# A decoder layer: two neighbouring tokens in each partition, neighbours copied within SBUF, candidates innermost, normalisations on ScalarE, a new order of steps

### What does this kernel compute?

```python
x = layernorm(x + local_attn(x))       # |i - j| <= 2, or i == 0, or j == 0; scores below 0 are gated out
x = layernorm(x + xattn(x, ctx_512))   # causal self-attention plus cross-attention to 64 tokens
x = layernorm(x + ffn(x))              # silu(gate) * up, hidden 384
```

### What was edited?

Tokens lie as 2 * p + t, so a partition holds two neighbouring tokens. Their keys and values are written to slots 4 and 5 of a window `kv_win`; two copies from SBUF to SBUF bring the two tokens of the partition before into slots 2 and 3 and of the partition after into slots 6 and 7. Token 0's key and value, computed once for all elements at the start (`start.kv0`), come from DRAM into slots 1 and 8. Slots 0 and 9 hold the sum of values. The local tiles (`lsc`, `lneg`, `lexp`, `lgated`, `prod2`) have the candidates innermost, seven wide. The normalisation becomes an activation with bias and scale on ScalarE, for which GpSimd computes -mean * rstd. The order strings of all engines are new.

```diff
@@ order of steps (SyncE whole, of the others the first line)
-    "-16:k_in -22:load_x -16:v_in -13:parts_out -17:kv_out -13:parts_in -12:shift_in -6:store -17:load_ctx",
+    "2:parts_in -2:row0_in -6:load_x -2:spread 8:store 3:shift_in -1:load_ctx 1:parts_out",
 PE_ORDER = [
-    "3:attend.1 3:attend.2 2:early.3 6:x2t 4:tail.self0 -12:start.u 2:late.3 3:attend.3 2:early.4 3:attend.4",
...
+    "5:up.0 4:pv.self3 2:early.1 3:attend.0 2:late.1 -34:start.c 3:attend.1 4:tail.self0 -43:start.u 3:attend.2",
...
 DVE_ORDER = [
-    "-3:start.bp 1:early.0 1:late.0 6:hid.2 -2:mix.0 4:moments2 1:late.1 1:early.1 -1:res1 6:res3 -2:mix.1",
...
+    "-1:total 2:early.0 2:late.0 5:ga.0 -1:none 0:ctxn 5:hid.0 -1:den 2:late.1 2:early.1 4:tail.self0 2:late.2",
...
@@ SyncE
-            def kv_out(k):
+            def spread(k):
                 sp.wait_ge(l_emptied, got("kv", k))
-                for dram, c in ((k_dram, 0), (v_dram, E)):
-                    sp.dma_start(dram[k, PAD:PAD + S, :].rearrange("(t p) e -> p t e", p=P),
-                                 kv_sb[:, k % 2, :, c:c + E]).then_inc(kv_written[k % 2], 16)
...
+                win, own = kv_win[:, k % KVBUF, :, :].rearrange("p s c -> p (s c)"), slice(4 * 2 * E, 6 * 2 * E)
+                done = kv_spread[k % KVBUF]
+                sp.dma_start(win[1:P, 2 * 2 * E:4 * 2 * E], win[0:P - 1, own]).then_inc(done, 16)
+                sp.dma_start(win[0:P - 1, 6 * 2 * E:8 * 2 * E], win[1:P, own]).then_inc(done, 16)
@@ ScalarE
+            def normalise(k, which, res, dst, done):
+                act.wait_ge(rstd_ready[which], 2 * (k + 1))
+                for t in range(NT):
+                    last = A(dst[:, t, :], res[:, t, :], ACT.Identity, bias=shifted[which][:, t:t + 1], scale=rstd[which][:, t:t + 1])
+                last.then_inc(done, 1)
@@ VectorE
-                V.tensor_reduce(lsc[:, 0:CAND, t * H:(t + 1) * H], prod[:, t, :, :, :], X, ALU.add).then_inc(lsc_ready, 1)
+                V.tensor_reduce(lsc[:, t, :, 1 - t:CAND + 1 - t].rearrange("p h c -> p c h"), prod[:, t, :, :, :], X, ALU.add).then_inc(lsc_ready, 1)
...
                 V.tensor_reduce(ctxr[:, t * H:(t + 1) * H, :].rearrange("p h d -> p (h d)"),
-                                prod2[:, t, :, :].rearrange("p c e -> p e c"), X, ALU.add).then_inc(ctxr_ready, 1)
+                                prod2[:, t, :, :, :].rearrange("p h d c -> p (h d) c"), X, ALU.add).then_inc(ctxr_ready, 1)
...
-            def normalise(k, which, res, dst, done):
-                dve.wait_ge(rstd_ready[which], k + 1)
-                for t in range(NT):
-                    last = V.tensor_scalar(dst[:, t, :], res[:, t, :], mv[which][:, t, 0:1], rstd[which][:, t:t + 1],
-                                           ALU.subtract, ALU.mult)
-                last.then_inc(done, 1)
@@ GpSimd
             def mixes(k, t):
-                pool.wait_ge(v_shifted, 48 * (k + 1))
                 pool.wait_ge(none_ready, k + 1)
                 if k >= 1:
                     pool.wait_ge(ctxr_ready, 2 * k - 1 + t)
-                TT(prod2[:, t, :, :].rearrange("p c (h d) -> p c h d", d=D),
-                   v_sh[:, t, :, :].rearrange("p c (h d) -> p c h d", d=D),
-                   lgated[:, :, t * H:(t + 1) * H].unsqueeze(3).broadcast_to([P, CAND + 1, H, D]), ALU.mult).then_inc(prod2_ready, 1)
+                first = 0 if t == 0 else FIRST[t]
+                values = kv_win[:, k % KVBUF, first:first + CAND + 1, E:2 * E]
+                TT(prod2[:, t, :, :, :].rearrange("p h d c -> p c h d"), values.rearrange("p c (h d) -> p c h d", d=D),
+                   lgated[:, t, :, :].rearrange("p h c -> p c h").unsqueeze(3).broadcast_to([P, CAND + 1, H, D]), ALU.mult
+                   ).then_inc(prod2_ready, 1)
...
                 TT(veps[which][:, :], mv[which][:, :, 1], small[:, 0:2], ALU.add).then_inc(veps_ready[which], 1)
-                pool.wait_ge(veps_ready[which], k + 1)
+                TT(negmean[which][:, :], mv[which][:, :, 0], small[:, 4:6], ALU.mult).then_inc(veps_ready[which], 1)
+                pool.wait_ge(veps_ready[which], 2 * k + 1)
                 TT(rstd[which][:, :], veps[which][:, :], small[:, 2:4], ALU.pow).then_inc(rstd_ready[which], 1)
+                pool.wait_ge(rstd_ready[which], 2 * k + 1)
+                TT(shifted[which][:, :], negmean[which][:, :], rstd[which][:, :], ALU.mult).then_inc(rstd_ready[which], 1)
```

More of the change, by code:

```diff
@@ L24 @@
 HPAD = 32
-PAD = WIN // 2
+KVBUF = 2
+SLOTS = WIN + 5
+FIRST = (1, 3)
+BELOW = -1e-30
 SP_ORDER = [
-    "-16:k_in -22:load_x -16:v_in -13:parts_out -17:kv_out -13:parts_in -12:shift_in -6:store -17:load_ctx",
+    "2:parts_in -2:row0_in -6:load_x -2:spread 8:store 3:shift_in -1:load_ctx 1:parts_out",
 ]
 PE_ORDER = [
[7 rows of a table removed]
[7 rows of a table added]
 ]
 ACT_ORDER = [
[5 rows of a table removed]
[6 rows of a table added]
 ]
 DVE_ORDER = [
[6 rows of a table removed]
[6 rows of a table added]
 ]
 POOL_ORDER = [
-    "-4:products.0 3:rstd.2 1:mask.0 1:mask.1 1:mask.2 -4:products.1 1:mask.3 1:mask.4 2:tail.y 1:mask.5",
-    "-2:rstd.1 1:mask.6 5:rstd.3 1:mask.7 1:mask.8 1:mask.9 1:mask.10 1:mask.11 -4:mixes.0 1:mask.12 1:mask.13",
-    "-4:mixes.1 -2:rest 1:mask.14 1:mask.15 -2:lo",
+    "3:mask.13 3:mask.14 3:mask.15 -3:products.0 0:rest 2:mask.0 0:lo 2:mask.1 2:mask.2 2:mask.3 -2:mixes.0",
+    "5:rstd.3 2:mask.4 2:mask.5 3:tail.y -2:mixes.1 -1:rstd.1 2:mask.6 2:mask.7 2:mask.8 -3:products.1 2:mask.9",
+    "3:rstd.2 2:mask.10 2:mask.11 2:mask.12",
 ]
@@ L69 @@
     "v": [f"pv.{u}" for u in PV_UNITS] + ["tail.self0", "tail.cross", "tail.self1", "tail.y", "tail.proj"],
-    "t": ["start.q0", "start.u", "start.c", "start.bp", "x2t", "up.0", "up.1", "up.2", "down"],
+    "t": ["start.q0", "start.u", "start.c", "start.kv0", "start.bp", "x2t", "up.0", "up.1", "up.2", "down"],
 }
@@ L111, in decoder_layer @@
     BIAS = 5 * E
-    PADS = 9
+    PADS = 12
     parts_dram = nc.dram_tensor("parts_dram", [P, TERMS, COLS], bf16).ap()
-    k_dram = nc.dram_tensor("k_dram", [B, S + 2 * PAD, E], f32).ap()
-    v_dram = nc.dram_tensor("v_dram", [B, S + 2 * PAD, E], f32).ap()
+    kv0_dram = nc.dram_tensor("kv0_dram", [B, 2 * E], f32).ap()
     turns = bank_turns(PE_ORDER)
@@ L152, in decoder_layer @@
         ones = sb("ones", [P, P])
-        small = sb("small", [P, 4])
+        small = sb("small", [P, 6])
         bv_both = sb("bv_both", [P, 1])
@@ L162, in decoder_layer @@
         ctxt_sb = sb("ctxt_sb", [CC, CBUF, 2 * SC])
-        kv_sb = sb("kv_sb", [P, 2, NT, 2 * E])
+        kv_win = sb("kv_win", [P, KVBUF, SLOTS, 2 * E])
         q_sb = sb("q_sb", [P, NT, E])
-        k_sh = sb("k_sh", [P, NT, CAND, E])
-        v_sh = sb("v_sh", [P, NT, CAND + 1, E])
         prod = sb("prod", [P, NT, CAND, H, D + 1])
-        lsc = sb("lsc", [P, CAND + 1, NT * H])
+        lsc = sb("lsc", [P, NT, H, CAND + 1])
         lmax = sb("lmax", [P, NT * H])
-        lneg = sb("lneg", [P, CAND, NT * H])
-        lexp = sb("lexp", [P, CAND, NT * H])
-        lgated = sb("lgated", [P, CAND + 1, NT * H])
+        lneg = sb("lneg", [P, NT, H, CAND + 1])
+        lexp = sb("lexp", [P, NT, H, CAND + 1])
+        lgated = sb("lgated", [P, NT, H, CAND + 1])
         lsum = sb("lsum", [P, NT * H])
@@ L175, in decoder_layer @@
         lrec = sb("lrec", [P, NT * H])
-        prod2 = sb("prod2", [P, NT, CAND + 1, E])
+        prod2 = sb("prod2", [P, NT, H, D, CAND + 1])
         ctxr = sb("ctxr", [P, NT * H, D])
@@ L186, in decoder_layer @@
         q0t = sb("q0t", [P, B])
-        q0_heads = sb("q0_heads", [P, B, HPAD])
         u_sb = sb("u_sb", [P, B, HPAD])
@@ L241, in decoder_layer, with none_slot @@
         rstd = [sb(f"rstd{i}", [P, NT]) for i in range(3)]
+        negmean = [sb(f"negmean{i}", [P, NT]) for i in range(3)]
+        shifted = [sb(f"shifted{i}", [P, NT]) for i in range(3)]
         wgu_int = th[:, :, :].rearrange("p c t -> p (c t)").bitcast(i32)
         wd_int = hid[:, :, :].rearrange("p c t -> p (c t)")[:, 0:3 * E].bitcast(i32)
+        q0_heads = y_t[:, 0:2, :].rearrange("p g q -> p (g q)").rearrange("p (b h) -> p b h", h=HPAD)
+        kv0 = yt[0:B, :]
         bias_f32, bias_rest = full[:, 0:BIAS], rest[:, 0:BIAS]
         bias_parts = parts[:, :, 0:BIAS]
-        cand_bias = prod2[:, 0, 0:2, :].rearrange("p c e -> p (c e)")[:, 0:CAND * NT * H]
+        cand_bias = prod2[:, 0, :, :, :].rearrange("p h d c -> p (h d c)")[:, 0:CAND * NT * H]
+        def none_slot(tile):
+            return bass.AP(tile[:, :, :, :].tensor, 0, [[NT * H * (CAND + 1), P], [H * (CAND + 1) + CAND, NT], [CAND + 1, H]])
         bank_l = ps("bank_l")
@@ L268, in decoder_layer @@
         pads_set, zeros_set = sem("pads_set"), sem("zeros_set")
-        pads_written = sem("pads_written")
         stacks_set = sem("stacks_set")
@@ L278, in decoder_layer @@
         ctx_loaded = [sem(f"ctx_loaded{i}") for i in range(CBUF)]
-        kv_written = [sem("kv_written0"), sem("kv_written1")]
```

(136 more changed lines are left out.)

20 lines of the change are left out of this document (removed), and 33 rows, old and new, of tables (ACT_ORDER, DVE_ORDER, PE_ORDER).

### What did one profiled run look like?

How to read it: one execution, slowest core, us unless ns; L and a number is a source line. 1 busy time by engine, 2 the same in 40 slices (tenths; PEclk the granted TensorE clock), 3 DMA queues, 4 the chain that set the end, 5 groups by cost and what they waited for, 6 DMA issues and landing times.

```text
span 612.1 us, 12093 instructions
## 1 busy us (share of the span) xinstructions
PE 483.1 (79%) x4146; PEld 342.3 (56%) x4146; DVE 458.8 (75%) x1104; ACT 311.8 (51%) x776; POOL 317.7 (52%) x468
## 2 busy tenths in 40 slices
PE   1602473779799799989898979898989999899654
PEld 0502352545466566757576757676767767665433
DVE  5206845868588859899989899999999778764533
ACT  1201141227376737676666666666657667576110
POOL 0006563537477645957575757676865446254101
PEclk9855655859799969999989999999999999999966
DMA  6775459577695948576575666686738366200000
GB/s 183 197 190 159 151 159 199 170 140 201 110 218 157 195 128 179 183 129 209 85 220 84 218 93 210 101 231 113 188 52 167 98 97 135 45 20 12 9 9 17
DMA packets 112472, 83.56 MB, mean 137 GB/s; under 512 B 23548, under 2 KB 103708, under 8 KB 112412
## 3 DMA queue, kind: packets, MB, share of 16 engines
q1 hardware_dynamic: 112412, 82.80, 57.2%
HBM read 55.45 MB, written 26.80 MB: 134 GB/s over the span
## 4 chain that ended last, share of the span: by engine, by line
PE 30%; DVE 23%; DMA 14%; SPq 7%; issue 6%; POOL 4%; ACT 4%; DVEq 0%; POOLq 0%; ACTq 0%
DMA kc_st<-parts_dram 9%; DMA parts_dram<-parts 5%; DVE rmax L1059 4%; PE bank_t L686 3%; DVE rmax L1052 3%; PE bank_v L622 3%; DVE lsc L924 3%; DVE o_sb L1028 2%; POOL parts L1198 2%; POOL rest L1194 2%; PE bank_t L678 2%; PE bank_m L568 2%; PE bank_t L679 1%; ACT parts L712 1%; PE bank_p L551 1%
## 5 line engine op out<-in xcount | busy, mean ns | idle before, releaser
L820 ACT ACTIVATE p_self<-bank_s 128x384 f32<-128x384 f32 x256 | 118.5, 489 | 16.8 <-PE bank_s L604 12.4
L1059 DVE TENSOR_REDUCE rmax<-bank_m 128x8 f32<-128x512 f32 x128 | 87.3, 682 | 41.7 <-PE bank_m L583 41.7
L1204 POOL TENSOR_SCALAR_AFFINE_SELECT p_self<-p_self 128x256 f32<-128x256 f32 x256 | 98.6, 407 | 29.4 <-ACT p_self L820 28.4
L1052 DVE TENSOR_REDUCE rmax<-bank_m 128x2 f32<-128x512 f32 x128 | 87.1, 681 | 7.0 <-PE bank_m L569 6.9
L1182 POOL TENSOR_TENSOR prod<-v_sh,lgated 128x896 f32<-128x896 f32 x32 | 56.0, 1756 | 67.8 <-issue 45.7
L1173 POOL TENSOR_TENSOR prod<-k_sh,q_sb 128x768 f32<-128x768 f32 x32 | 57.9, 1815 | 53.2 <-DMA k_sh<-k_dram 51.4
L603 PE MATMUL bank_s<-q_st,k_st 100*128 100x256 bf16 x256 | 62.8, 276 | 1.0 <-ACT p_self L820 0.6
L568 PE MATMUL bank_m<-k_st,q_st 96*128 96x512 bf16 x128 | 51.3, 401 | 12.8 <-DVE shift_t L1082 9.3
L712 ACT ACTIVATE y_t<-bank_v 128x256 f32<-128x256 f32 x96 | 36.5, 381 | 47.2 <-PE bank_v L626 36.9
L580 PE MATMUL bank_m<-k_st,q_st 96*128 96x256 bf16 x128 | 36.5, 285 | 26.8 <-DMA kc_st<-parts_dram 21.4
L972 DVE TENSOR_REDUCE ctxr<-prod 128x128 f32<-128x896 f32 x32 | 54.6, 1705 | 3.5 <-POOL prod L1182 3.5
(11 more groups left out here) (174 smaller groups left out, 1182.1 us busy)
## 6 DMA issues: line engine op xcount, KB each, us to landing
q_st<-parts_dram SPq DMA_DIRECT2D x32, 384.0 KB, 6.4
k_sh<-k_dram SPq DMA_DIRECT2D x32, 320.0 KB, 3.3
v_sh<-v_dram SPq DMA_DIRECT2D x32, 320.0 KB, 3.8
parts_dram<-parts SPq DMA_DIRECT2D x16, 384.0 KB, 3.2
k_st<-parts_dram SPq DMA_DIRECT2D x32, 192.0 KB, 5.8
parts_dram<-parts SPq DMA_DIRECT2D x16, 256.0 KB, 3.4
parts_dram<-parts SPq DMA_DIRECT2D x16, 240.0 KB, 3.4
parts_dram<-parts SPq DMA_DIRECT2D x16, 160.0 KB, 3.2
```

The lines of the kernel that those rows point to most:

```text
L820: A(p_self[:, (4 * g + r) % RING, :], bank_s[u % 2][:, 0:3 * P], ACT.Exp, scale=SCALE).then_inc(s_emptied[u % 2], 1)
L1052: V.tensor_reduce(rmax[:, :, pair, 1], bank_m[0][:, :].rearrange("p (v k) -> p v k", v=2), X, ALU.max).then_inc(m_emptied[0], 1)
L1059: V.tensor_reduce(rmax[:, :, pair, 2:6].rearrange("p j s -> p s j"), bank_m[1][:, :].rearrange("p (s j k) -> p s j k", j=2, k=SC), X, ALU. ...
L1204: nc.gpsimd.affine_select(out=diag, in_=diag, compare_op=ALU.is_ge, fill=0.0, base=0, pattern=[[0, 2], [1, P]], channel_multiplier=-1).the ...
```

### How fast was the old version?

| | |
|---|---|
| time, median of 3 | 615.75 us (614.99 to 618.07) |
| the profiled execution's own time | 613.8 us |
| its span | 612.1 us |
| busy PE / DVE / ACT / POOL | 483.1 / 458.8 / 311.8 / 317.7 us |
| DMA moved | 83.56 MB in 112472 packets |

### What happened to the run time?

Change in run time: +35.3%.

The kernel became slower by a third: 834.38 us median (831.7 to 836.1, four runs) against 616.86 us of the kernel before, ratio 1.3528, 95% interval 1.347 to 1.3586.

A forecast was written before the change was run, and what follows sets the result against it. From 250 us VectorE was taken as the bound (169.2 of 180 us busy), TensorE right behind (164.0). 616 - 17 (those rounds) - 10 (DMA trips) - 7 (one round less in ramp or drain) = 582 us, range 556 to 608.

The forecast's parts named there:

- The neighbour traffic falls from 1792 KB to about 764 KB a batch element: First rounds: less neighbour traffic should shorten the DMA trips by 1.5 us in each of seven rounds, 10 us.
- the trip of the bf16 parts to DRAM and back: In the chain between 70 and 250 us, with a landing of 7.07 us; expected 1.5 us shorter in seven rounds.
- GpSimd's strided product doubling: GpSimd's mixing product (1742 ns) writes with a stride; if doubled, 3.5 us more a round, ending near 630 us; slower: 0.09.
- VectorE's relief: From 250 us on, VectorE's work falls by about 4.6 us a round through moved normalisations and faster reductions.
- The reduction over the candidates: VectorE's reduction of the mixed values: from 1713 ns to an estimated 1.07 us, 1.3 us less a round for two.
- The normalisations: Taken from VectorE, 3.3 us a round; ScalarE takes about 2 us a round and has room.
- TensorE would be the next bound: From 250 us on, TensorE's 164.0 busy us in 6.2 rounds leave only 2.6 us a round to gain.
- the 17 of the prediction's sum: The gain of 2.6 us a round, left by TensorE, over seven rounds from 250 us on, put at 17 us.

### Why was the prediction wrong?

The prediction was 582 us (556 to 608), faster with a chance of 0.87; the kernel took 834.4 us. The cause is the shape of the two new copies, which bring a partition its neighbours' keys and values within SBUF. Each moves 127 partitions, and a transfer of 127 rows is carried by one DMA engine out of sixteen: its packets of 2048 bytes ran one after another, 84 ns each, and the pair took 24 us to land. Issued as 112 and 15 rows, the same copies landed in 5.8 us and the kernel took 568.8 us, 7.7% less than before; the shape of 127 rows put into one load of the kernel before cost that kernel 110 us (616.9 to 727.3).

The Trainium skill's page "DMA: Bandwidth & Descriptors" states the rule in its section "Why a DMA increments its semaphore by 16 and not by 1": the number of engines is the largest number up to 16 that divides the slowest dimension of both sides, "127 partitions or a `[1, 1]` scalar → 1". The traces agree: on average 1.0 packet was in flight with 127 rows, 3.9 with each copy issued as 124 rows and 3.

Step by step:

- "The neighbour traffic falls from 1792 KB to about 764 KB a batch element, which should shorten the DMA trips": this is the step that failed. The bytes did fall (83.56 to 66.67 MB in all), but time was taken from the bytes: the landing of the two new copies, and the wait for it, were put at nothing without a reason. The loads replaced took 3.3 and 3.8 us; the copies with fewer bytes took 24. With the copies split, the trip of the bf16 parts to DRAM and back, from which 10 us were to come, got shorter only in part: the largest way out took 2.6 us against 3.2 before and the keys' way back 5.0 against 5.8, but the queries' way back took 6.7 against 6.4.
- The one way to a loss that the prediction priced was GpSimd's strided product doubling, with an end near 630 us. The product went from 1742 to 1899 ns, 9% more; with the copies split it is there too, and that kernel is faster than the one before. A slow copy was not among the rivals.
- How 24 us become a longer round: two engines wait in each. GpSimd runs its program in order, and the first product of a round, which needs the copies, waited 18 us. TensorE's first attend step waited 14 us (112.3 us in eight rounds) for the small transfer of the shifts, a quarter of whose packets ran only after the copies; ScalarE and VectorE then waited for TensorE (130.5 and 139.2 us in eight rounds). With the copies alone moved to ScalarE's queue, the wait of that attend step was 3.2 us and the kernel still took 836.4 us: the late product now held up the subtraction behind it (`rest`), ScalarE waited up to 13.2 us for that and TensorE up to 11.1 us for ScalarE. A round took 43.2 us, with the copies split 27.0. The difference of 16.2 us over 16 batch elements is 259 us, and the two profiled executions differ by 831.7 - 576.7 = 255.0.
- VectorE's relief came, but smaller than the 4.6 us a round that were forecast, and hidden. The reduction over the candidates took 1078 ns (estimate 1.07 us), as forecast. The normalisations left VectorE for ScalarE at 486 ns each, 2.9 us a round where the prediction had about 2. VectorE's busy time fell by 57.3 us, 3.6 us a batch element: the 1070 ns of one normalisation, taken from 255 to 430 us, were 679 on average over the whole kernel before.
- That TensorE would be the next bound, at some 26.5 busy us a round and with 2.6 us to gain, holds with the copies split: TensorE is busy 179.05 of 180 us, and a round takes 27.0 us where the kernel before took 29.5. (2.6 us over seven rounds are 18 us, not the 17 of the prediction's sum.) The 568.8 us lie inside the range of the prediction, but they belong to another kernel. How much of these 48 us each part of the change brings was not tried one by one.

### What carries over to other kernels?

Before a transfer is called small, look at its row count and not only at its bytes: a shift by one partition gives 127 rows, and that shape ran on one engine. Cut such a transfer into a part with a multiple of 16 rows and the rest: 112 and 15 rows did better than 124 and 3. The marks of it in this profile were a landing of 24 us beside a DMA share of 0.08, near one sixteenth, and stretches in which all engines idle together while most of the DMA engines idle too. Look also at what small transfers stand behind it on the same queue.

### What was not expected of the hardware?

- Cutting 127 rows into 112 and 15 put 8.2 packets in flight on average, cutting into 124 and 3 put 3.9; a packet of 2048 bytes took 104 ns (median) instead of 84 in the first of the two.
- A transfer of 32 KB, issued 6.6 us after the first of the slow copies on the same queue, released its waiter 18 us later: 96 of its 128 packets ran while the copies were moving, the last 32 only behind their last packet. With the copies on another queue the wait for it fell from 13.9 to 3.2 us.
- A load of 127 rows and 2560 bytes a row, from DRAM in the kernel before, landed 10.6 to 11.0 us after the last of the four issues of its group, which themselves took the queue another 4.5 us; with 128 rows the median to landing was 3.3 us.
- An activation that writes 128x128 took 486 ns with both scale and bias from SBUF; the same normalisation took VectorE 351 ns for x and 1070 ns for o_sb from 255 to 430 us of the kernel before. Why two of one shape differ there stays open.
